# Describing the loads of a gated channel kernel in rows of 4096 bytes

## The diff under test

The loads of `img` are given a limit on the length of a row. A load of one tile, before 128 rows of 16384 bytes (or of 8192 in the first half's pieces), is described as rows of 4096 bytes. Destination, source, order and semaphores are the same; stores are not touched.

```diff
     SLOTS = min(3, N)
     NS = 2
+    LOAD_ROW = 4096
     SUM = HW // NS
...
                 for t in range(T):
                     tile = FIRST_TILE[side] + t
                     for (lo, hi), done in zip(load_pieces(n, side), loaded[n, side, t]):
-                        sp.dma_start(img[:, n % SLOTS, tile, lo:hi], x_t[n, tile, :, lo:hi]).then_inc(done, 16)
+                        sp.dma_start(img[:, n % SLOTS, tile, lo:hi], x_t[n, tile, :, lo:hi],
+                                     max_dma_last_dim=LOAD_ROW).then_inc(done, 16)
```

## The computation

```python
def _L0_conv_ref(x, w_q, b_q, w_loc, b_loc):      # x: (32, 512, 64, 64) float32
    N, C, H, W = x.shape
    xl, xr = jnp.split(x, 2, axis=1)
    Ch = C // 2
    g = jnp.mean(xl, axis=(2, 3)).reshape(N, 1, Ch)
    q = jax.nn.sigmoid(_conv1d(g, w_q, b_q))[:, 0, :]
    qk = q[:, :, None] * q[:, None, :]
    qk = jax.nn.softmax(qk.reshape(N, Ch * Ch), axis=-1).reshape(N, Ch, Ch)
    value = xl.transpose(0, 2, 3, 1).reshape(N, H * W, Ch)
    att = jnp.einsum('npc,ncd->ndp', value, qk).reshape(N, Ch, H, W)
    x1 = xl * att
    gl = jnp.mean(xr, axis=(2, 3)).reshape(N, 1, Ch)
    al = jax.nn.sigmoid(_conv1d(gl, w_loc, b_loc)).reshape(N, Ch, 1, 1)
    x2 = xr * al + xr
    return jnp.concatenate([x1, x2], axis=1) + x
```

## The kernel as it stood

| what | value |
|---|---|
| time, median of 3 runs | 207.63 us (207.33 to 207.76) |
| the profiled execution: span of the slowest core | 205.4 us |
| spans of the 8 cores | 200.1 to 205.4 us |
| PE busy | 152.5 us (74%) |
| ACT busy | 73.0 us (36%) |
| DVE busy | 71.0 us (35%) |
| moved by DMA on this core | 67.17 MB, mean 327 GB/s |
| chain that ended last, by engine | PE 44%, DMA 35%, ACT 3%, DVE 2% |
| loads, issue to landing, median | 33.7 us for 2048 KB, 13.6 us for 1024 KB |
| stores, issue to landing, median | 27.2 us for 2048 KB, 27.9 us for 1024 KB |

### One profiled run, no edit

One profiled execution on the slowest core, in us unless ns is written; L12 is line 12 of the kernel. 1 busy time (PEld: TensorE's weight loads), 2 busy tenths in 40 slices (PEclk: granted clock), 3 DMA queues, 4 the chain that ended last, 5 costly groups with the idle time before them and its releaser, 6 DMA issues.

```text
span 205.4 us, 1209 instructions; the slowest of 8 cores (200.1 to 205.4 us)
## 1 busy us (share of the span) xinstructions
PE 152.5 (74%) x352; PEld 72.7 (35%) x352; DVE 71.0 (35%) x81; ACT 73.0 (36%) x89; POOL 4.4 (2%) x11
## 2 busy tenths in 40 slices
PE   0002539999999999999999999999999999600000
PEld 0000424444644544464445445444544454100000
DVE  1093010323223429522322873043249295200000
ACT  0085397764300099951007996300393000000000
POOL 8000000000000000000000000000000000000000
PEclk9999999988888888888888888888888888855555
DMA  4899999999999999999999999999999999999994
GB/s 117 194 303 319 367 341 329 360 345 333 327 357 335 341 325 399 380 360 306 217 348 297 313 309 278 370 399 353 359 353 338 346 351 351 345 356 358 327 410 165
DMA packets 6613, 67.17 MB, mean 327 GB/s; under 512 B 720, under 2 KB 720, under 8 KB 1744
## 3 DMA queue, kind: packets, MB, share of 16 engines
q1 hardware_dynamic: 6464, 67.11, 96.9%
q10 hardware_dynamic: 144, 0.01, 0.0%
HBM read 33.56 MB, written 33.55 MB: 327 GB/s over the span
## 4 chain that ended last, share of the span: by engine, by line
PE 44%; DMA 35%; ACT 3%; DVE 2%; issue 2%; SPq 1%; DVEq 0%; ACTq 0%
PE att L355 40%; DMA img<-x 22%; DMA out<-img 13%; ACT sum_junk L205 2%; PE z_left L329 2%; PE z_left L324 1%; DVE img L277 1%; PE z_right L345 1%; PE z_left L337 1%; SPq L143 1%; ACT prob L217 0%; DVE left_rep L258 0%; DVE prob L270 0%; ACT tanh_q L212 0%; DVE half_q L263 0%
## 5 line engine op out<-in xcount | busy, mean ns | idle before, releaser
L355 PE MATMUL att<-img,prob 128*128 128x512 f32 x256 | 137.8, 705 | 1.0 <-DVE prob L270 1.0
L355 PEld LDWEIGHTS att<-img,prob 128*128 128x128 f32 x256 | 56.3, 224 | 72.1 <-issue 72.1
L277 DVE SCALAR_TENSOR_TENSOR img<-att,img 128x1024 f32<-128x1024 f32 x32 | 39.1, 1223 | 80.3 <-PE att L355 80.3
L205 ACT ACTIVATE sum_junk<-img 128x2048 bf16<-128x2048 f32 x32 | 61.1, 1909 | 9.8 <-DMA img<-x 8.0
L324 PE MATMUL z_left<-band_q,left_rep 128*128 128x256 f32 x16 | 6.3, 508 | 21.9 <-DVE left_rep L258 21.9
L223 ACT ACTIVATE gain<-z_right,half_bias 128x2 f32<-128x2 f32 x4 | 1.0, 262 | 58.3 <-PE z_right L345 58.3
L292 DVE TENSOR_SCALAR img<-img,gain 128x4096 f32<-128x4096 f32 x8 | 18.5, 2350 | 0.4
L324 PEld LDWEIGHTS z_left<-band_q,left_rep 128*128 128x128 f32 x16 | 3.6, 244 | 25.0 <-issue 24.9
L212 ACT ACTIVATE tanh_q<-z_left,half_bias 128x258 f32<-128x258 f32 x4 | 1.9, 477 | 12.9 <-PE z_left L329 12.9
L205 ACT ACTIVATION_READ_ACCUMULATOR sum_junk<-img 128x1 f32 x32 | 6.0, 187 | 0.0
L329 PEld LDWEIGHTS z_left<-left_rep,band_q 128*128 128x128 f32 x32 | 5.7, 251 | 0.4
(11 more groups left out here) (15 smaller groups left out, 11.1 us busy)
## 6 DMA issues: line engine op xcount, KB each, us to landing
img<-x SPq DMA_DIRECT2D x14, 2048.0 KB, 33.7
out<-img SPq DMA_DIRECT2D x14, 2048.0 KB, 27.2
img<-x SPq DMA_DIRECT2D x4, 1024.0 KB, 13.6
out<-img SPq DMA_DIRECT2D x4, 1024.0 KB, 27.9
taps<-conv ACTq DMA_DIRECT2D x1, 6.0 KB, 9.0
```

Source lines behind the costliest of these rows:

```text
L205: nc.scalar.activation(sum_junk[:, :], img[:, n % SLOTS, FIRST_TILE[side] + t, s * SUM:(s + 1) * SUM], ACT.Copy, accum_out=into[:, t, s:s ...
L277: nc.vector.scalar_tensor_tensor(xl, att[:, (n * G + g) % GBUF], 1.0, xl, ALU.add, ALU.mult)\
L355: att_mm = nc.tensor.matmul(att[:, group % GBUF, d, :], prob[:, n % 2, c, d * P:(d + 1) * P], img[:, n % SLOTS, c, g * GC:(g + 1) * GC], s ...
```

## Measured

Change in run time: +0.86%.

The changed kernel took 209.53 us (median of 8 runs, 208.59 to 210.50) against 207.48 us of the kernel before, timed beside it (206.54 to 208.11). The ratio is 1.0086, with a 95% interval of 1.0058 to 1.0115: slower by 2.05 us. The spans of the 8 cores in the profiled execution were 202.8 to 207.7 us.

What follows compares the result with a forecast made beforehand. The prediction took the transfer of the kernel's own bytes, on full DMA engines, as the bound. It summed 207.6 + 0.5 (extra rows) - 0.9 (start) = 207.2 us, 8 in 10 between 204.2 and 210.4 us.

Steps and rivals of the forecast that it cites:

- The frame: Whole kernel: DMA engines, at 0.99 to 1.03 of their time, transfer without gaps, so only the rate counts.
- the price of a row: Loads' 5888 extra rows: about zero for writes, up to 3 ns for reads, 0 to +1.1 us; +0.5 in the sum.
- a gain at the start: Start, loads alone: smaller rows may let cores share memory more evenly, returning 0.9 us of 1.4 us.
- The way to the other side: Loads: read rows cost 8 ns each, or finer read-write mixing costs 1.5% of rate; 210.6 us; slower overall 0.34.
- the mixing of reads with writes: Where reads and writes mix: finer mixing lowers the common rate by 1.5%, giving 210.6 us; no chance of its own.

## Review

### Why the forecast of a slight gain was wrong

The forecast was 207.2 us, a gain of 0.4 us; measured was a loss of 2.05 us, 209.53 us.

**The main cause.** Loads in rows of 4096 bytes are themselves slower, whatever else runs. With everything left out but the 18 loads and one store at the end, the short rows took 118.02 us and the long rows 116.22 us: 1.80 us, against the 2.05 us that the change cost the whole kernel. Each is a median of 4 runs and the runs of the two don't overlap; by their intervals the difference is uncertain by about 0.7 us, so the loads alone account for half of the loss at least, and perhaps for all of it. The transfers have no gap to hide this in, so it goes into the end almost whole. Whether the memory, the DMA engines or the description of the rows is slow was not tried, and neither was a single core by itself.

**Where it is lost.** Not evenly. In the traces of the kernels before and after, up to 16 MB the mean core was 0.29 us behind, at 24 MB 1.54 us and at 26 MB 1.86 us. The largest piece is a dip on all eight cores from 54 to 62 us, 305 GB/s for 345, worth 8 x 40 / 345 = 0.9 us. It comes when each DMA engine has taken about 256 rows. Loading another tile at that point left it in place (310 GB/s). Giving the first 8 MB rows of 2048 bytes, so that the 256th row came at 30 us, moved it there (284 GB/s, mean of the cores from 31 to 37 us; one run). With rows of 2048 bytes throughout, the kernel took 2.75% longer, about 5.7 us, and its trace has a step of 1.4 us behind the 256th row, a second of 1.4 us behind the 512th and one of 0.6 us near the end of the first 14 loads. With long rows an engine had taken only 152 rows by 95 us, and with 8192-byte rows 232, so the loads of the first three images never meet such a dip; rows of 8192 bytes cost nothing that could be measured (ratio 0.9997, 0.9969 to 1.0025). Why the count matters was not tried; it stays open. So does the rest of the loss, of which 14 x 10 / 340 = 0.4 us lie between 62 and 76 us (330 GB/s for 340).

**The frame was right, one of its grounds was not.** The forecast said that the line of transfers sets the end and that only the rate counts. That held: in the kernel with long rows, waits that left at most two tiles under way held SyncE's issue of the loads until 70 us, and with it the first stores, and changed nothing (ratio 1.0002, 0.9972 to 1.0031), while the 1.86 us that the change had lost by 26 MB were still lost at 64 MB (2.14 us). But the forecast took the full busy share of the DMA engines, at 306 to 352 GB/s, for their limit. In shorter stages the same core of the kernel before shows a full share at half and at more than the mean rate:

```profile
core 0: us, PE busy (x) PEld busy (x) DVE busy (x) ACT busy (x) POOL busy (x), PEclk, DMA share, GB/s
80.00:84.00 4.00, 4.00 (x9) 1.63 (x8) 3.48 (x3) 3.82 (x5) 0.00 (x0) 0.81 0.99 418
98.00:102.00 4.00, 4.00 (x12) 2.06 (x11) 1.78 (x3) 0.00 (x0) 0.00 (x0) 0.81 1.03 221
```

The share only says that packets were under way, not how fast they went.

**First step that failed: the price of a row was taken from stores.** The forecast saw stores of 4096-byte rows move at 353 GB/s against 345 for a mix of larger rows, and called a row that is written free. For a row that is read it allowed up to 3 ns, up to 1.1 us in all, and put 0.5 us into the sum. The whole change cost 2.05 us, four times that and above the upper end. Stores are no measure of loads: the eight stores of whole tiles in rows of 2048 bytes, 7168 rows more, took the kernel only from 206.04 to 206.41 us (ratio 1.0018, 0.9985 to 1.0050). From 86 to 94 us, where the kernel before has stores alone, each of the 8 cores moved 351 to 353 GB/s, with each packet's bytes spread over its own time. The Trainium skill, page "HBM Reference", section "Specifications (TRN2)", gives about 358 GB/s for a core when both cores of a pair stream; this stretch agrees to within 2%. It is no ceiling here: all eight cores moved 418 to 430 GB/s from 80 to 84 us, where the loads end and the stores begin, and in the changed kernel 406 to 430 GB/s from 84 to 86 us, of stores but for 2 GB/s. Loads stay lower, at 336 to 345 GB/s with long rows (means of the cores between 38 and 62 us).

**Second step that failed: a gain at the start.** The forecast saw one core with 189 GB/s from 5 to 10 us beside another with 287, and counted 0.9 us back for smaller rows that share the memory more evenly. After the change it was 298 and 208, exchanged and not evened, and the mean core had its first 2 MB at 10.72 us instead of 10.28. Uneven rates in one profile were read as a property of the rows. Without this term the forecast would have been a loss of 0.5 us.

**The way to the other side was near in the number, not in the mechanism.** It was named as 8 ns of the engine for a row that is read, or 1.5% of the rate, with 210.6 us. The shortest packets do have such a cost: in the trace of the kernel before they cluster at 611 ns for 16384 bytes, 309 for 8192 and 159 for 4096, that is 150.7 ns for 4096 bytes and about 8 ns for a row. The Trainium skill, page "DMA: Bandwidth & Descriptors", section "Why small descriptors are slow (HBM only)", tells of a fixed cost of about 3 cycles for each packet; that the cost is fixed agrees with these three durations. But a fixed cost is not what was paid here: by 16 MB the change had given each engine 167 rows more (3906 rows for 1233, over 16 engines), which at 8.3 ns would have made 1.4 us, and the lag was 0.29 us. Nor was it the mixing of reads with writes, as the loads alone lost without a store beside them. That the total came near 210.6 us was luck.

### What to carry to other kernels

Where loads bound a kernel with all cores reading, try rows of 8192 bytes or more first: here 8192 cost nothing, 4096 cost 0.9% and 2048 cost 2.75%, while stores in rows of 2048 bytes cost 0.2%, which the noise doesn't tell from nothing. Price a change of loads by loads and one of stores by stores, and before giving a loss to "overhead for each row", plot the bytes moved against time in both traces: a cost for each row is a slope, and the largest piece of this one was a step. A queue that held its issuing engine until 70 us cost nothing here, as it never ran empty, even though stores waited behind it.

### What the runs showed of the hardware that was not expected

- The rate of loads fell on all cores at once when each DMA engine had taken about 256 rows: to 273 GB/s (mean, 31 to 37 us) with 2048-byte rows and to 305 (54 to 62 us) with 4096. The kernel with eight stores in 2048-byte rows passed that count at about 101 us, among stores and loads, with no dip to be seen (mean of the cores 314 GB/s from 100 to 110 us, 297 with long rows).
- The shorter the rows, the fewer bytes SyncE could have under way. With rows of 16384 bytes it had issued its first 14 loads (25.2 MB) by 24 us, when a core had moved 6.5 MB on average; with 4096 bytes it needed until 60 us, and with 2048 bytes until 69 us. At that moment the mean core had 7.0 MB still to move with 4096 bytes and 4.9 MB with 2048, about 107 and 151 rows for each engine; the load in hand is 32 and 64 of them. So some 75 to 87 rows stood ahead of it, by this estimate.
- Loads of image data alone ran no faster than loads beside the compute engines: 337 GB/s against 336 as the mean of the cores from 38 to 54 us, with long rows.
- A busy share of 1.0 went with 221 GB/s (98 to 102 us) and with 418 GB/s (80 to 84 us) on one core of the kernel before.
